# Softmax denominators computed in a compact form during attention, moves placed last in each unit, and local attention over 192 keys

### What does this kernel compute?

```python
# layer 0, attention: key j reaches query i if i - 64 <= j <= i
allowed = (j <= i) & (j >= i - 64)
attn = softmax(q @ k.T * D_K ** -0.5 + where(allowed, 0, -inf))
s = (attn @ v) @ w_o
# layer 0, feed-forward: the same reach, in each of 2 layers
mask = (i < j) | (i > j + 64)
attn = softmax(where(mask, -max, sim)); o = attn @ v; x = x + o @ wo; ...   # then an MLP
# layer 1, attention: causal, all earlier keys
# layer 3, attention: no mask, two softmaxes of each head
o = a1 - lam * a2
o = o * rsqrt(mean(o * o) + eps) * w * (1 - LAMBDA_INIT)
return o @ w_proj.T + b_proj
# each layer
x = x + attention(norm(x)) * silu(feed_forward(norm(x)))
```

### Which lines change?

The maps of units and packs use a reach of 64 keys before the tile. `post` loses its first loop. In `tiled`, after each step, SyncE's queue gathers the denominator rows into a 64 x 64 tile (one for each half), VectorE inverts it, the queue writes it to memory and reads it back broadcast over 32 partitions each, and GpSimd (A0, A3) or VectorE (A1, and each last step) multiplies `B.o`; for A3 it also adds the halves and squares. In `windowed`, `moved(u - 2)` comes after the unit's own work on ScalarE and VectorE. Context lines and hunks for allocation are cut.

```diff
@@ -74,6 +75,12 @@
+        last = [(k + 1) * len(self.items) // self.steps + 1 for k in range(self.steps)]
+        self.after_rows = {i: k for k, i in enumerate(last)}
+        at = 20 if halves == 2 else 6 if window else 12
+        self.invert_at = {(i + 1, at): k for k, i in enumerate(last) if i + 1 < len(self.items)}
+        self.even_at = {(i + 2, 14): k for k, i in enumerate(last) if i + 2 < len(self.items)} if sieve else {}
+        self.per_even = 4 if halves == 2 else 1
@@ -115,7 +122,7 @@
-            k0 = max(qt - 1, 0) * P if self.window else 0
+            k0 = max(qt * P - REACH, 0) if self.window else 0
@@ -134,7 +141,7 @@
-                q1 = min(kt * P + 2 * P - base, BL) if self.window else BL
+                q1 = min(kt * P + P + REACH - base, BL) if self.window else BL
@@ -264,6 +271,8 @@
+            b.den, b.inv = c.f32(64)[0:64 * a.halves, :], c.f32(64)[0:64 * a.halves, :]
+            b.spread = c.f32(a.halves * SEQ).rearrange("p (h t) -> p h t", h=a.halves)
@@ -407,9 +417,9 @@
-            n = BLOCKS * 4 * a.halves
...
-            return Events("post_", den=n, log=n, inv=n, norm=n, od=m, sq=m, ms=m, log2=m, rstd=m, on=m,
+            d = 16 * a.halves * a.steps
+            return Events("post_", den=d, out_den=d, back=d, inv=a.halves * a.steps, norm=a.per_even * a.steps, ms=m, log=m, rstd=m, on=m,
@@ -512,6 +522,29 @@
+                po = POST[a.name]
+                def gather(s):
+                    b, g = divmod(s, 4)
+                    sp.wait_ge(*e["taken"]((s + 1) * a.fills * len(a.items) // a.steps))
+                    for h in range(a.halves):
+                        sp.dma_start(B.den[64 * h:64 * h + 64, :], B.o[8:P:32, h, g, b * SEQ:(b + 1) * SEQ]).then_inc(po["den"].sem, 16)
+                def write_back(s):
+                    sp.wait_ge(*po["inv"](a.halves * (s + 1)))
+                    for h in range(a.halves):
+                        sp.dma_start(dens[s % 2, h], B.inv[64 * h:64 * h + 64, :]).then_inc(po["out_den"].sem, 16)
+                def spread_out(s):
+                    sp.wait_ge(*po["out_den"](16 * a.halves * (s + 1)))
+                    if s >= 1:
+                        sp.wait_ge(*po["norm"](a.per_even * s))
+                    for h in range(a.halves):
+                        sp.dma_start(B.spread[:, h, :], dens[s % 2, h].unsqueeze(1).broadcast_to((4, 32, SEQ))).then_inc(po["back"].sem, 16)
@@ -522,9 +555,22 @@
+                    done = a.after_rows.get(i - 1)
+                    if done is not None:
+                        write_back(done)
+                    if i in a.after_rows:
+                        gather(a.after_rows[i])
...
+                    if done is not None:
+                        spread_out(done)
+                for i, s in a.after_rows.items():
+                    if i >= len(a.items):
+                        gather(s)
+                    if i + 1 >= len(a.items):
+                        write_back(s)
+                        spread_out(s)
@@ -554,9 +600,19 @@
-        def unit_events(a):
-            return [(s, k) for s in range(a.steps) for k in range(a.ring)]
+        def even(eng, a, B, s):
+            po = POST[a.name]
+            b, g = divmod(s, 4)
+            t = slice(b * SEQ, (b + 1) * SEQ)
+            eng.wait_ge(*po["back"](16 * a.halves * (s + 1)))
+            for h in range(a.halves):
+                eng.tensor_tensor(B.o[:, h, g, t], B.o[:, h, g, t], B.spread[:, h, :], ALU.mult).then_inc(po["norm"].sem, 1)
+            if a.halves == 2:
+                eng.wait_ge(*po["norm"](4 * s + 2))
+                eng.tensor_tensor(B.o[:, 0, g, t], B.o[:, 0, g, t], B.o[:, 1, g, t], ALU.add).then_inc(po["norm"].sem, 1)
+                eng.wait_ge(*po["norm"](4 * s + 3))
+                eng.tensor_tensor(B.o[:, 1, g, t], B.o[:, 0, g, t], B.o[:, 0, g, t], ALU.mult).then_inc(po["norm"].sem, 1)
@@ -580,7 +636,7 @@
-                    k0, k1 = max(qt - 1, 0) * P, (qt + 1) * P
+                    k0, k1 = max(qt * P - REACH, 0), (qt + 1) * P
@@ -589,7 +645,7 @@
-                            pe.matmul(cols[:, :, 0:P], R["identb"][:, :], R["masks"][:, 1:2, :].broadcast_to((P, 2, P)),
+                            pe.matmul(cols[:, :, 0:REACH], R["identb"][:, :], R["masks"][:, 1:2, P - REACH:P].broadcast_to((P, 2, REACH)),
@@ -603,7 +659,7 @@
-                                at = c * 256 + k * P
+                                at = c * 256 + (k if u >= 2 else 0) * P
@@ -619,8 +675,9 @@
-                                mm = pe.matmul(bank[6 + qt % 2][rows, g * P:(g + 1) * P], BF.V[:, kt, g * P + 64 * r:g * P + 64 * r + 64],
-                                               BF.T[:, u % 2, r, c, k, :], start=g == 0 and k == 0, stop=k == len(kts) - 1, skip_group_check=True)
+                                keys = slice(P - REACH, P) if kt < qt else slice(0, P)
+                                mm = pe.matmul(bank[6 + qt % 2][rows, g * P:(g + 1) * P], BF.V[keys, kt, g * P + 64 * r:g * P + 64 * r + 64],
+                                               BF.T[keys, u % 2, r, c, k, :], start=g == 0 and k == 0, stop=k == len(kts) - 1, skip_group_check=True)
@@ -671,7 +728,7 @@
-                                pe.matmul(cols[:, :, 0:P], R["identb"][:, :], R["masks"][:, 1:2, :].broadcast_to((P, n, P)),
+                                pe.matmul(cols[:, :, 0:REACH], R["identb"][:, :], R["masks"][:, 1:2, P - REACH:P].broadcast_to((P, n, REACH)),
@@ -750,32 +807,30 @@
-                i = 0
-                for n in range(BLOCKS):
-                    for hg in range(a.halves * 4):
-                        h, g = divmod(hg, 4)
-                        if i >= 2:
-                            pe.wait_ge(*e["log"](i - 1))
-                        pe.matmul(bank[i % 2], R["denrow"][:, :], B.o[:, h, g, blk(n)], start=True, stop=True) \
-                          .then_inc(e["den"].sem, 1)
-                        i += 1
-                for n in range(BLOCKS):
+                def projected(n):
...
-                        for g in range(4):
-                            k = 4 * n + g
-                            pe.wait_ge(*e["sq"](k + 1))
-                            if k >= 2:
-                                pe.wait_ge(*e["log2"](k - 1))
-                            pe.matmul(bank[4 + k % 2], R["blk32"][:, :], B.o[:, 1, g, blk(n)], start=True, stop=True) \
-                              .then_inc(e["ms"].sem, 1)
...
-                    else:
-                        pe.wait_ge(*e["norm"](4 * n + 4))
...
+                for n in range(BLOCKS):
+                    pe.wait_ge(*e["norm"](a.per_even * 4 * (n // SB + 1)))
+                    if a.halves == 2:
+                        for g in range(4):
+                            k = 4 * n + g
+                            if k >= 2:
+                                pe.wait_ge(*e["log"](k - 1))
+                            pe.matmul(bank[4 + k % 2], R["blk32"][:, :], B.o[:, 1, g, blk(n)], start=True, stop=True) \
+                              .then_inc(e["ms"].sem, 1)
+                        if n >= 1:
+                            projected(n - 1)
+                    else:
+                        projected(n)
+                if a.halves == 2:
+                    projected(BLOCKS - 1)
@@ -1122,16 +1177,17 @@
-                    if u >= 2:
-                        moved(u - 2)
-                    n = 256 if u >= 2 else P
+                    n = P + REACH if u >= 2 else P
+                    x = P - REACH if u >= 2 else 0
...
-                            act.activation(BF.P[:, u % 4, r, c * 256:c * 256 + n], score_ring[u % 2][:, r * BL + c * 256:r * BL + c * 256 + n], ACT.Exp,
+                            act.activation(BF.P[:, u % 4, r, c * 256 + x:c * 256 + x + n], score_ring[u % 2][:, r * BL + c * 256:r * BL + c * 256 + n], ACT.Exp,
...
+                    if u >= 2:
+                        moved(u - 2)
@@ -1188,35 +1244,29 @@
-                i = 0
-                for n in range(BLOCKS):
-                    for hg in range(a.halves * 4):
-                        act.wait_ge(*e["den"](i + 1))
-                        if i >= 2:
-                            act.wait_ge(*e["norm"](i - 1))
-                        act.activation(B.PT[:, i % 2, :], bank[i % 2], ACT.Ln).then_inc(e["log"].sem, 1)
-                        act.wait_ge(*e["log"](i + 1))
-                        act.activation(B.PT[:, i % 2, :], B.PT[:, i % 2, :], ACT.Exp, scale=-1.0).then_inc(e["inv"].sem, 1)
-                        i += 1
-                for n in range(BLOCKS):
-                    if a.halves == 2:
-                        for g in range(4):
-                            k = 4 * n + g
-                            act.wait_ge(*e["od"](k + 1))
-                            act.activation(B.o[:, 1, g, blk(n)], B.o[:, 0, g, blk(n)], ACT.Square).then_inc(e["sq"].sem, 1)
-                        for g in range(4):
-                            k = 4 * n + g
```

(76 more changed lines are left out.)

### What did one profiled run look like?

One profiled execution on the slowest core, in us unless ns is written; L12 is line 12 of the kernel. 1 busy time (PEld: TensorE's weight loads), 2 busy tenths in 40 slices (PEclk: granted clock), 3 DMA queues, 4 the chain that ended last, 5 costly groups with the idle time before them and its releaser, 6 DMA issues. The chain is left out here.

```text
span 2946.3 us, 48381 instructions
## 1 busy us (share of the span) xinstructions
PE 2334.7 (79%) x19059; PEld 1034.0 (35%) x19162; DVE 1782.8 (61%) x3278; ACT 1489.7 (51%) x3040; POOL 228.1 (8%) x336
## 2 busy tenths in 40 slices
PE   5897888787887589988333455999999999877998
PEld 2463454435453223233222321222222222224775
DVE  4443766566764577724999437888888888252111
ACT  3354555445453356763000042777777777873333
POOL 2000212030300213210000010000000000000000
PEclk8999999999999689998555675999999999998999
DMA  3311000000000511000000003000000000001000
GB/s 112 74 35 58 1 1 1 1 29 1 1 1 1 172 19 34 12 29 1 3 3 3 3 8 108 1 12 12 12 1 12 12 12 1 1 0 58 1 1 15
DMA packets 33727, 63.52 MB, mean 22 GB/s; under 512 B 8163, under 2 KB 11660, under 8 KB 32348
## 3 DMA queue, kind: packets, MB, share of 16 engines
q1 hardware_dynamic: 33500, 60.42, 7.3%
HBM read 39.95 MB, written 19.92 MB: 20 GB/s over the span
## 5 line engine op out<-in xcount | busy, mean ns | idle before, releaser
L1182 ACT ACTIVATE arena<-psum 128x512 f32<-128x512 f32 (+1 forms) x1472 | 770.4, 593 | 300.6 <-PE psum L699 197.9
L1490 DVE TENSOR_REDUCE m_part<-psum 128x2 f32<-128x1024 f32 (+1 forms) x640 | 744.0, 1204 | 131.7 <-PE psum L666 113.6
L699 PE MATMUL psum<-arena 128*128 128x512 bf16 (+3 forms) x1593 | 454.0, 352 | 29.3 <-ACT arena L1182 11.5
L728 PE MATMUL psum<-arena 128*32 128x512 f32 (+3 forms) x3392 | 385.6, 538 | 19.3 <-ACT arena L1182 8.5
L666 PE MATMUL psum<-arena 24*128 24x512 bf16 (+4 forms) x1664 | 295.5, 371 | 65.0 <-DVE m_part L1490 28.3
L699 PEld LDWEIGHTS psum<-arena 128*128 128x128 bf16 x1696 | 131.4, 97 | 440.0 <-ACT arena L1182 292.3
L948 PE MATMUL psum<-arena 64*32 64x32 bf16 x6144 | 63.1, 190 | 179.5 <-issue 97.0
L666 PEld LDWEIGHTS psum<-arena 24*128 24x128 bf16 (+1 forms) x1664 | 72.4, 93 | 284.6 <-issue 155.4
L1924 POOL TENSOR_TENSOR arena<-arena 128x512 f32<-128x512 f32 x64 | 112.2, 1753 | 653.7 <-DVE arena L1601 653.7
L1391 ACT ACTIVATE arena<-psum,arena 128x512 f32<-128x512 f32 x128 | 87.8, 687 | 138.3 <-PE psum L1019 138.3
L1028 PEld LDWEIGHTS psum<-arena 128*128 128x128 f32 x1024 | 134.1, 192 | 60.5 <-issue 60.0
(11 more groups left out here) (251 smaller groups left out, 3308.9 us busy)
## 6 DMA issues: line engine op xcount, KB each, us to landing
parts<-arena SPq DMA_DIRECT2D x72, 256.0 KB, 3.3
arena<-parts SPq DMA_DIRECT2D x64, 192.0 KB, 5.8
arena<-parts SPq DMA_DIRECT2D x64, 96.0 KB
arena<-in_f_w SPq DMA_DIRECT2D x2, 2048.0 KB
arena<-arena SPq DMA_DIRECT2D x128, 4.0 KB
arena<-in_f_tab SPq DMA_DIRECT2D x1, 2048.0 KB
arena<-in_f_qk SPq DMA_DIRECT2D x2, 1024.0 KB
arena<-in_f_up SPq DMA_DIRECT2D x1, 2048.0 KB
```

The source lines that it names most:

```text
L699: mm = pe.matmul(dst[:, at:at + q1 - q0], keys_of(r, True, slot, c, slice(kt * P, (kt + 1) * P)), B.Q[a.key_rows(r, True), slot, c, base + ...
L728: mm = pe.matmul(dst[r, q0:q1], B.V[:, b, g, kt, r], p, start=first and k == 0, stop=last and k == len(segs) - 1, skip_group_check=True)
L1182: act.activation(B.PT[:, n % 8, 0:cols], bank[a.logit_banks[n % len(a.logit_banks)]][:, 0:cols], ACT.Exp, scale=a.scale) \
L1490: dve.tensor_reduce(row[:, h0:h1 + 1:h1 - h0], score_ring[r % 2].rearrange("p (r x) -> p r x", r=2)[:, :, 0:x1 - x0], AX_X, ALU.max).then_ ...
```

### What were the times without the change?

| what | value |
|---|---|
| median of three runs | 2945.17 us (2943.74 to 2945.18) |
| profiled execution, its own time | 2948.07 us |
| its span | 2946.3 us |
| TensorE matmuls busy | 2334.7 us (79%) |
| VectorE busy | 1782.8 us (61%) |
| ScalarE busy | 1489.7 us (51%) |
| GpSimd busy | 228.1 us (8%) |
| mean granted TensorE clock | 0.896 of full |
| write of 256 KB to scratch, issue to landing | 3.3 us |
| read of 192 KB from scratch, issue to landing | 5.8 us |

### What was predicted before the run?

With the ring open, the busiest engine, TensorE, was to bound the wide-head local attention; the first was already close to TensorE-bound. Savings of 50 + 25 + 53 + 12 - 2 = 138 us gave 2807 us, range 2765 to 2860.

### What happened to the run time?

New time over old: 0.973, so faster.

The changed kernel takes 2865.18 us (median of four runs, 2861.72 to 2866.72), beside 2944.45 us for the kernel before on the same chip. The ratio is 0.973, with a 95% interval from 0.9714 to 0.9747: faster by 79 us, where 138 us were forecast. The profiled execution took 2866.72 us with a span of 2864.8 us.

The account below looks back on a forecast made before the run.

Parts of the forecast that it names:

- the last end's missing 14: End of the last attention: about 98 us were to shrink to a serial chain plus norm pairs with projections, 53 us saved.
- the ring of a wide-head unit opens: Wide-head local attention: maximum, division, transposes, move no longer wait in turn; 4.55 to 3.6-3.7 us a unit, 50 us.
- what the narrow window does for TensorE: Wide-head unit on TensorE: scores and masks about 1.5 us, transposes and weighing 1.1 each, 3.6 to 3.7 us in all.
- 25 us were forecast from its columns: First local attention, close to TensorE-bound: packed columns per head and step fall from 1920 to 1472, saving 25 us.
- the serial chain of the denominators: Last end, one step's chain: gather 3, reciprocal 0.5, write 3, broadcast read 6, products 5, together 17 us.
- in the other two ends, 19 us of passes become a chain of about 12: Ends of first and second attentions: ScalarE's denominator passes give way to a shorter chain, 6 us saved each.
- broadcast read 6: Last attention's end: reading the inverted denominators back, broadcast, was to take 6 us of the 17 us chain.
- norm pairs and projections: Last attention's end: 16 norm pairs of 1.25 us with their projections were to take 28 us.
- one chain behind the last step: Attention ends: only one step's serial chain was counted, 17 us at the last end, about 12 at the other two.
- the forecast gave it 2 us: Products made during attention: mostly hidden under TensorE, with 2 us lost to VectorE.
- The forecast's worst case: Last attention: in-order queue holds back maxima TensorE needs, 20 us in each of eight steps; near 2970 us; slower: chance 0.03.
- the 63 forecast: New denominators in all: 53 us at the last end plus 12 at the other two, less 2 for VectorE's products.

### Why was the prediction half right?

The time fell by 79 us of the 138 forecast and lay 5 us above the range. **The main cause of the outcome.** The kernel is faster because three places gained 107 us and two lost 23. The four wide-head local attentions went from 384.4 to 339.7 us, chiefly through the order of the moves; the end of the last attention from 96.8 to 57.6 us, since 32 pairs of Ln and Exp left it; and the first attention from 171.1 to 148.4 us through its narrower window. The losses, 15.3 us at the end of the first attention and 7.5 us inside the second, and 7 us of the last end's missing 14, come mostly from one thing: the inverted denominators are read back, broadcast, in a transfer that keeps a quarter of the 16 DMA engines busy and takes 8 us. With that read cut into four and nothing else changed, the kernel took 2830.22 us, the end of the first attention 33.6 us instead of 47.7, the second attention 276.1 instead of 283.6, and the last end 50.5 instead of 57.6. (An end is the work between the last weighted sum of an attention and its last projected block.)

**Right: the ring of a wide-head unit opens.** The wide-head stages work in units, 14 of full width in each. The forecast was that with the move behind the maximum a unit falls from 4.55 to 3.6 or 3.7 us, worth 50 us. It fell to 3.7, worth 45. With the moves put first again, 192 keys kept, the four stages took 370.8 us and VectorE's copies came 4.02 us apart; with 256 keys in both local attentions, but the moves last, 347.4 us. So the order alone brings 37 us, the narrower window alone 14, or about 25 without the 11 us that two of the stages lost there while TensorE's granted clock was about 0.53, and the two together 45: each makes the other's limit the next one.

**Right in size, wrong inside: what the narrow window does for TensorE.** The forecast added up 1.5 us of scores and masks and 1.1 each of transposes and weighing. Scores and masks took 1.2, and the 16 weighing matmuls rose from 1.10 to 1.54: matmuls over 64 rows alternate with matmuls over 128, and the weight loads pause 0.17 us at each change. With all 128 rows weighed (that run adds 64 columns of old values to the sum, so it shows a price only) the four stages fell to 327 us, 12.6 less, and the kernel to 2844.69 us. So the half-height form costs more than the 7.7 us that the narrower window brings to these stages once the moves are last.

**Right: the first attention.** 25 us were forecast from its columns, 22.7 came. With 256 keys again it took 172.1 us, where the kernel before took 171.1.

**Wrong: the serial chain of the denominators.** The step that failed was "in the other two ends, 19 us of passes become a chain of about 12" (the sum took 6 us for each, though 19 less 12 is 7), with "broadcast read 6" for two halves at the last end. One broadcast read of 512 KB took 8 us, and two took 13.1. At the end of the second attention, where one chain alone stood, it took 14.3 us in place of 17.8 us of passes, and the projections behind it took 2.2 us longer at a granted clock of 0.74 over their first 8 us, where it was 1.00 before, so 1.4 us came of 6. At the last end, gather 2.6, reciprocal and scaling 0.9, write 2.4 and products 4.9 us came about as estimated. The norm pairs and projections behind them took 34 us, not 28. The chain of waits at the end of the last attention is:

```profile
2531.61 1.99 DMA arena<-arena
...
2533.62 0.56 DVE arena L1568
...
2535.03 1.84 DMA dens<-arena
...
2537.51 12.46 DMA arena<-dens
...
2550.00 2.37 DVE arena L610 x2
```

The estimate of the read came from transfers of 192 and 256 KB that took 5.8 and 3.3 us, without asking how this one's shape is spread over the DMA engines. Its outermost dimension is four, and the DMA share stood at 0.25 during it. Issued as four reads of 128 KB with 32 outermost, the same bytes showed shares of 0.64 to 0.92 and took 4.1 to 4.3 us, and the kernel 2830.22 us. The Trainium skill, "DMA: Bandwidth & Descriptors", section "Rules for kernel authors", states that an outermost dimension of fewer than 16 confines the whole transfer to at most that many DMA engines; the trace agrees, a share of 0.25 for a size of four. Read into only 8 rows of each 32, a quarter of the bytes, the kernel took 2824.71 us. That is 5.5 us less, and the intervals of the two ratios to the kernel before overlap (0.9562 to 0.9610 and 0.9559 to 0.9635); the end of the first attention was 29.1 us in place of 33.6. Bytes are the smaller part.

**Wrong: one chain behind the last step.** The forecast counted one step's chain there. The first attention has steps of about 15 us, and a round of gather, reciprocal, write, read and product took 10 us behind its end. Each spread waits for the product of the step before, and SyncE's queue works in order, so when the last step ended three reads were still due: 29 us to the landing of the last, where 12 were forecast for the whole chain. The next gather, 16 KB issued right behind a read, landed only together with it, 7.2 to 7.8 us later; with the reads cut into four it landed after 2.4 us. Gathering one step earlier took that end from 47.7 to 38.1 us, while the attention before it grew by 6.6 us; that run also moved the product in the second attention, and took 2856.01 us in all. In the second attention VectorE reached the product before the read had landed and waited in order, 1.2 to 2.5 us in each of three steps, 5.3 us of the 7.5 lost, which TensorE felt:

```profile
DVE arena L610 <- DMA arena<-dens: 28.2, 5, 12.9
```

These are the waits of VectorE over that attention in the changed kernel: us in total, number, and longest. The other two, 12.9 and 10.1 us, lie behind its last maxima, where nothing waits for them. With four reads those of the steps are gone and the attention is back at 276.1 us, products included: the work added to VectorE is free there, where the forecast gave it 2 us, and only the wait was not.

**Missed: TensorE after the pause.** Nothing runs on TensorE in the first attention's end for 31 us. Its granted clock was 0.50 within the pause, which is 1.2 GHz, averaged 0.68 over the first 8 us of projections, and was 1.00 over the next 9 (the column before the last two):

```profile
241.00:249.00 8.00, 7.97 (x13) 3.52 (x14) 0.00 (x0) 0.60 (x1) 0.00 (x0) 0.68 0.00 0
249.00:258.00 9.00, 8.54 (x20) 3.42 (x18) 0.00 (x0) 1.62 (x3) 0.00 (x0) 1.00 0.00 0
```

The copy of the first projected block ended 6.9 us after TensorE started on it. In the kernel before, where denominator matmuls ran right up to the projections, it was 4.2 us; the next blocks came 3.4 us apart in both. So 2.7 us were lost. The Trainium skill, "TensorE: Matmul & The Clock Gate", section "What's actually happening", says that throttled is the default state and activity releases it; the trace agrees, 0.50 while TensorE stood still and 1.00 in the last 9 us of the projections.

**The forecast's worst case did not come.** The in-order queue held back nothing in the last attention: 797.3 us against 796.2.

With the denominators put back alone the kernel took 2882.05 us, which fixes their worth at 17 us of the 63 forecast, or 46 of the 59 us missed. The rest is 5 us in the wide-head stages, 2 in the first attention, and about 6 us of small shifts between stages, not explained further.

### What carries over to other kernels?

Before a broadcast or gather is put on a serial path, read the DMA share of a transfer of the same shape: the outermost dimension can cost more than the bytes. When work is moved out of a stage's end into a lagging pipeline, count how many of its rounds are still due when the last step ends, not one. Where several engines pass work round a ring, the oldest work can go last: here that order was worth 37 us. And narrowing an operand to half the rows has to be weighed against the change of matmul height it brings, 12.6 us in the four stages here.

### What did the runs show of the hardware?

- One read of 512 KB with an outermost dimension of four took 7.6 to 8.2 us at a DMA share of 0.25; the same bytes in four reads with 32 outermost took 4.1 to 4.3 us at 0.64 to 0.74. The first left 4 packets of under 512 bytes, the four reads 16 each.
- A gather of 16 KB issued right behind such a read landed after 7.2 to 7.8 us, where it took 2.4 us by itself at the second attention's end, and 2.4 us right behind the four reads.
- Sixteen fp32 weighing matmuls took 1.54 us when pairs over 64 and 128 rows alternate, and 1.10 us when all use 128.
- In a kernel with the moves first, TensorE's granted clock was 0.53 over 18 us behind the last maxima of a wide-head stage, where it was 1.00 with the moves last; from the last maximum to its end the stage took 5.7 us more.
- A product of 128 x 1024 in fp32 took 2.35 us on GpSimd and 1.23 us on VectorE; during the last attention GpSimd's products cost no visible time.
